# Attention in steps of half a group's queries, with the row maxima of one step at a time

### What is the reference?

```python
qh, kh, vh = heads(x @ Wq), heads(latent_kv @ W_up_k), heads(latent_kv @ W_up_v)
scores = einsum('bhqd,bhkd->bhqk', qh, kh) * scale
decay = exp(-0.0001 * abs(idx[:, None] - idx[None, :]))
attn = softmax(clip(clip(scores) * decay), axis=-1)
out = einsum('bhqk,bhkd->bhqd', attn, vh)
...
x = layernorm(x + out @ Wo)     # then an expert layer, linear attention, a gated MLP, an expert layer
```

### Which lines change?

A group is done in two steps of 512 queries each. A score unit covers one tile of 128 keys and two heads x 512 queries instead of one head x 1024. The maxima are found, split, turned and stored one step at a time; the keys' side of the stack holds minus ones, so they are not negated. GpSimd splits them, the turned maxima land in a slot of the score ring, ScalarE copies them, and eight stores of one head each put them into the stack. 16 wide row units stand before the loop instead of 32. ScalarE and GpSimd no longer wait for all stores of the parts before the loop; GpSimd sets stack 2's rows in the middle of the first step. Row units are issued at 1.81 a score unit, nine ahead. The order is one flat list for all groups.

```diff
-TWO_ONES = float(np.array([0x3F803F80], np.uint32).view(np.float32)[0])
+MINUS_ONES = float(np.array([0xBF80BF80], np.uint32).view(np.float32)[0])
-RESERVE = 13
-NEG_AFTER = 5
-EARLY = 6
-TURN_AT = 1
-JUDGE_AT = 22
+ROWS_AHEAD = 9
+ROWS_PER_UNIT = 1.81
+NEG_AFTER = 3
+PV_AFTER = 2
+JUDGE_AT = 6
...
+        NS, NR = 2 * NG, SB * GH
+        ST, QT = SB // 2, S // 4
...
+        parts = [...
+                 [bf16_parts(spare[:, PARTS:2 * PARTS]), bf16_parts(spare[:, 0:PARTS])]]
+        weights_of = [whole[i // 2][:, i % 2 * 2 * S:(i % 2 + 1) * 2 * S].rearrange("p (h c) -> p h c", h=GH) for i in range(4)]
...
+        for step in range(NS):
+            for tile in range(SB):
+                units += [Unit(step, "tile", tile, j) for j in range(GH // 2)]
+                if tile % 2 and tile // ST == step % 2:
+                    units.append(Unit(step, "late", tile // 2, 0))
+        per_step = len(units) // NS
+        def planned():
+            plan, ring, found, waiting = [], 0, 0, []
+            rows, due = list(range(NR, NG * 2 * NR)), 0.0
...
+            for _ in range(2):
+                row()
+            plan.append(("high", 0, ring))
+            ring, found, ends = ring + 1, 1, {}
+            while len(rows) > NR * (NS - 1) - ROWS_AHEAD:
+                row()
+            for at, unit in enumerate(units):
+                if at % per_step == 0:
+                    while rows and rows[0] < (unit.step + 1) * NR:
+                        row()
+                        ends[rows[0] // NR - 1 if rows else NS - 1] = at
+                for step in range(found, NS):
+                    if step * NR + NR <= (rows[0] if rows else NS * NR) and (
+                            step == unit.step or at >= ends.setdefault(step, at) + NEG_AFTER):
+                        plan.append(("high", step, ring))
+                        ring, found = ring + 1, step + 1
+                plan.append(("unit", unit, ring))
+                ring += 1
+                where = at % per_step
+                for kind, when in (("out", 6), ("turn", 8), ("finish", 9)):
+                    if where == when and unit.step:
+                        plan.append((kind, unit.step - 1, None))
...
+                if unit.g + 2 < NG:
+                    plan.append(("load", unit.g + 2, at % (2 * per_step)))
+                if unit.kind == "late":
+                    waiting.append((at + PV_AFTER + 1, ("late", unit, 0)))
+                elif unit.pair == GH // 2 - 1:
+                    waiting += [(at + PV_AFTER + k, ("weigh", unit, k)) for k in range(2)]
+                due += ROWS_PER_UNIT
...
+        def store_high(eng, step):
+            rows = NPART * ST
+            for half in range(2):
+                for h in range(GH):
+                    eng.dma_start(stack[step // 2 % 3][KR:KR + NPART, half, 0, h, step % 2 * HALF:(step % 2 + 1) * HALF]
+                                  .rearrange("k (t c) -> k t c", c=P),
+                                  high_rows[step % 2][h * rows:(h + 1) * rows, :]).then_inc(high_in[step % 2], 16)
+        def split_maxima(eng, step):
+            base, top_of = step * 4, highest[step % 2]
+            eng.wait_ge(high_found, step + 1)
+            if step:
+                eng.wait_ge(scored, high_ring[step - 1] + 1)
+            eng.tensor_copy(high_parts[:, :, 0, :], top_of[:, :, :]).then_inc(high_split, 1)
+            ...
...  SyncE
-                def store_neg(g):
-                    sp.wait_ge(neg_copied, g.n + 1)
-                    for half in range(2):
-                        sp.dma_start(stack[g.third][KR:KR + NPART, half, 0, :, :]...
+                ring = 0
+                for kind, what, n in plan:
+                    if kind == "unit":
+                        ring = n
+                    elif kind == "load":
+                        load(what, n, ring)
+                    elif kind == "high" and what:
+                        sp.wait_ge(exped, n + 1)
+                        store_high(sp, what)
...  TensorE
+                def free(ring):
+                    if ring < 2:
+                        pe.wait_ge(row_done, NR)
+                    else:
+                        pe.wait_ge(exped, ring - 1)
+                def turn_high(step, ring):
+                    free(ring)
+                    pe.wait_ge(high_split, 4 * (step + 1))
+                    pe.transpose(score[ring % 2][0:GH * NPART * ST, 0:P // 2].bitcast(BF16),
+                                 high_parts[:, :, :, :], ident_b[:, :]).then_inc(scored, 1)
+                def score_unit(u, ring):
+                    third, begin = u.g % 3, u.side * HALF
+                    if u.kind == "tile" and u.tile == 0 and u.pair == 0:
+                        pe.wait_ge(stacks_in[1][third], (u.g // 3 + 1) * LOADS * 16)
+                        pe.wait_ge(high_in[u.side], (u.g + 1) * HIGHS * 16)
+                    free(ring)
+                    ...
+                            h = GH // 2 * u.pair + k
+                                    last = by_columns(out[:, k * HALF + a - begin:k * HALF + b - begin],
+                                                      stack[third][0:KX, half, 1, h, at:at + P], stack[third][0:KX, half, 0, h, a:b])
...  ScalarE
-            act.wait_ge(stored[0], 6 * 16)
-            act.wait_ge(stored[1], 12 * 16)
+            for n in range(2):
+                for k in range(NPART):
+                    act.wait_ge(kept[n][k], 16)
+            act.wait_ge(part[0][2], 4)
+            act.wait_ge(part[1][2], 4)
+                def copy_high(step, ring):
+                    act.wait_ge(scored, ring + 1)
+                    ...
+                    act.copy(high_rows[step % 2][:, :], score[ring % 2][0:GH * NPART * ST, 0:P // 2].bitcast(BF16)).then_inc(exped, 1)
...  GpSimd
-            pool.wait_ge(stored[0], 6 * 16)
-            pool.wait_ge(stored[1], 12 * 16)
-            pool.memset(stack[2][64:96, :, 1, :, :].bitcast(F32), TWO_ONES).then_inc(rows_set[2], 1)
+                for kind, what, n in plan:
+                    if kind == "unit":
+                        mask(what, n)
+                        if what is units[per_step // 2]:
+                            pool.wait_ge(stored[0], 6 * 16)
+                            pool.wait_ge(stored[1], 12 * 16)
+                            ...
+                            pool.memset(stack[2][64:96, :, 1, :, :].bitcast(F32), MINUS_ONES).then_inc(rows_set[2], 1)
+                    elif kind == "stage":
+                        stage(what)
+                    elif kind == "found" and what:
+                        split_maxima(pool, what)
...  VectorE
-            for n in range(NA // 2):
+            for n in range(NR // 2):
                 ...
                 wide_row_unit(n)
+                maxima(0)
+                split_maxima(dve, 0)
```

More of the change, by code:

```diff
@@ L218, in attention @@
         block = ctx.enter_context(nc.Block())
-        units = []
[L223 to L290, removed]
+        class Unit:
+            def __init__(self, step, kind, tile, pair):
+                self.step, self.kind, self.tile, self.pair = step, kind, tile, pair
+                self.g, self.side = step // 2, step % 2
+                self.diagonal = kind == "tile" and tile // ST == self.side
+                self.turn = step * SB + tile if kind == "tile" else self.g * ST + tile
@@ new lines, in attention, with row @@
+        units = []
+        for step in range(NS):
[7 more added lines that the diff above has]
+            rows, due = list(range(NR, NG * 2 * NR)), 0.0
+            def row():
+                n = rows.pop(0)
+                plan.append(("row", n, None))
+                if n % NR == NR - 1:
+                    plan.append(("found", n // NR, None))
+            for _ in range(2):
[20 more added lines that the diff above has]
+                        plan.append((kind, unit.step - 1, None))
+                if where == 9 and unit.side and unit.g + 1 < NG:
+                    plan.append(("stage", unit.g + 1, None))
+                if unit.g + 2 < NG:
[5 more added lines that the diff above has]
+                due += ROWS_PER_UNIT
+                if rows and due >= 1:
+                    row()
+                    due -= 1
+                waiting.sort(key=lambda i: i[0])
+                for _ in range(2):
+                    if waiting and waiting[0][0] <= at and (_ == 0 or waiting[0][0] < at):
+                        plan.append(waiting.pop(0)[1])
+                while rows and due >= 1:
+                    row()
+                    due -= 1
+            plan += [step for _, step in waiting]
+            return plan + [(kind, NS - 1, None) for kind in ("out", "turn", "finish")]
@@ new lines, in attention @@
+        plan = planned()
+        ring_of = {unit: ring for kind, unit, ring in plan if kind == "unit"}
+        high_ring = {step: ring for kind, step, ring in plan if kind == "high"}
```

(213 more changed lines are left out.)

168 lines of the change are left out of this document (31 added, 137 removed).

### Where does the old version spend its time?

The page is one execution under the profiler, slowest core; times in us unless marked ns, Lnnn a source line. Parts: engine busy times, 40 slices in busy tenths (PEclk is TensorE's granted clock), DMA queues, the critical chain, the costliest instruction groups (busy, mean ns, idle before and its releaser), DMA issues. The chain is left out here.

```text
span 1004.5 us, 25642 instructions
## 1 busy us (share of the span) xinstructions
PE 789.1 (79%) x10829; PEld 469.1 (47%) x10829; DVE 637.1 (63%) x1890; ACT 466.4 (46%) x689; POOL 223.2 (22%) x236
## 2 busy tenths in 40 slices
PE   6376999999999999999634958999994993137980
PEld 3001555555555555554523844666662561125760
DVE  2787779998979998960261252777776445742435
ACT  4521677776877687779431363343341312001223
POOL 2972121212121212112106434000000000034331
PEclk9555799999999999999856887999998895557995
DMA  5562213141313131000291016400000001001004
GB/s 177 146 189 79 64 30 70 31 73 31 77 27 74 26 78 19 3 5 4 78 290 43 23 57 226 142 2 2 1 2 4 1 0 42 0 19 34 24 27 129
DMA packets 46230, 58.95 MB, mean 59 GB/s; under 512 B 7541, under 2 KB 24894, under 8 KB 46113
## 3 DMA queue, kind: packets, MB, share of 16 engines
q1 hardware_dynamic: 42992, 51.47, 19.4%
q0 software_dynamic: 2304, 4.59, 1.7%
q10 hardware_dynamic: 816, 1.23, 0.4%
HBM read 42.07 MB, written 14.94 MB: 57 GB/s over the span
## 5 line engine op out<-in xcount | busy, mean ns | idle before, releaser
L818 DVE CUSTOM_DVE_ANT_0 junk<-row,rest 128x512 bf16<-128x512 f32 x448 | 294.3, 691 | 36.3 <-PE row L416 35.5
L638 ACT ACTIVATE prob<-score 128x1024 f32<-128x1024 f32 x256 | 253.0, 1027 | 86.8 <-PE score L416 86.4
L416 PE MATMUL score<-stack 75*32 75x128 bf16 (+3 forms) x3840 | 179.9, 298 | 9.0 <-ACT prob_late L642 7.2
L416 PE MATMUL row<-stack 72*32 72x512 bf16 x1792 | 179.6, 391 | 2.8 <-DVE top L818 1.7
L504 PE MATMUL out_ps<-prob,v_aug 128*32 128x256 f32 x2048 | 153.0, 383 | 0.0
L416 PEld LDWEIGHTS score<-stack 75*32 75x32 bf16 x3840 | 86.9, 97 | 78.9 <-ACT prob_late L642 16.8
L719 POOL TENSOR_SCALAR_AFFINE_SELECT prob<-prob 128x512 f32<-128x512 f32 x64 | 40.6, 634 | 271.9 <-ACT prob L638 271.9
L1371 PE MATMUL up_ps<-rows_t,up_w 128*128 128x320 f32 (+1 forms) x192 | 65.5, 471 | 15.5 <-ACT o_src L1430 7.1
L416 PEld LDWEIGHTS row<-stack 72*32 72x32 bf16 x1792 | 47.7, 95 | 62.6 <-DVE top L818 48.3
L504 PEld LDWEIGHTS out_ps<-prob,v_aug 128*32 128x32 f32 x2048 | 61.5, 112 | 30.6 <-issue 1.9
L1896 PE MATMUL outs<-vm_w,mixed 128*64 128x256 f32 x512 | 61.7, 381 | 1.8 <-issue 1.8
(11 more groups left out here) (307 smaller groups left out, 1128.4 us busy)
## 6 DMA issues: line engine op xcount, KB each, us to landing
stack<-parts_dram SPq DMA_DIRECT2D x288, 64.0 KB
parts_dram<-prob SPq DMA_DIRECT2D x12, 256.0 KB, 7.2
parts_dram<-stack SPq DMA_DIRECT2D x12, 256.0 KB, 4.0
results<-empty SPq DMA_DIRECT2D x12, 256.0 KB, 3.1
up_w<-in_L_ffn_w_dram SPq DMA_DIRECT2D x1, 2048.0 KB, 10.4
rows<-x_tok SPq DMA_DIRECT2D x8, 256.0 KB, 3.3
rows_in<-results SPq DMA_DIRECT2D x8, 256.0 KB, 4.6
up_w<-in_L_ffn_wg_dram SPq DMA_DIRECT2D x1, 2048.0 KB, 11.8
```

The source lines that it names most:

```text
L416: last = pe.matmul(out[c:c + 32, :], keys[:, c:c + 32], queries, start=True, stop=True)
L638: act.activation(prob[tile % 2][:, h, :], score[n % 2][:, :], ACT.Exp).then_inc(exped, 1)
L818: dve.tensor_tensor_reduce(junk[:, n % 2, :], row[:, n % 2, :], rest[:, at:at + HALF], 1.0, LOWEST, ALU.mult, ALU.max, top[:, 0, h, tile, ...
```

### What were the times without the change?

| | |
|---|---|
| time, median of 3 runs | 1006.85 us (1000.6 to 1006.98) |
| the profiled execution | 1005.96 us, span 1004.5 us |
| TensorE busy over the span | 789.1 us (79%) |
| VectorE, ScalarE, GpSimd busy | 637.1, 466.4, 223.2 us |
| 50 to 100 us | TensorE busy 34.26 us of 50, VectorE 41.94, GpSimd 25.70, granted clock 0.50 |
| 100 to 400 us | TensorE busy 97.03, 97.45, 97.41 us of each 100, VectorE 84.06, 86.35, 91.94, ScalarE 70.13, 73.89, 72.37; granted clock 0.94, 1.00, 1.00 |
| TensorE waiting in 95 to 490 us | for exponentials of the late part 7.2 us, for late masks 2.2, for the output's copy 1.3, for row maxima 1.1 |

### Faster or slower?

Change in run time: +5.4%.

The changed kernel takes 1058.39 us (median of 10 runs, 1050.55 to 1063.25), the kernel before 1004.68 us in the same session: 1.0541 times as long, 95% interval 1.0506 to 1.0575. The profiled execution took 1055.87 us, span 1054.4 us.

What follows compares the result with a forecast made beforehand. The prediction took TensorE to bound the attention stage. It listed -17, +7, -1.5, +7 and -5 us, stated their sum as -13.5 us, and expected 994 us, with 978 to 1008 holding it 8 times in 10.

Steps and rivals of the forecast that it cites:

- That TensorE is the limit of the loop: Attention stage: TensorE is the limit, busy 97% of 100 to 400 us, while the other engines have slack.
- the new path of the maxima: Each step: maxima cross GpSimd, TensorE, ScalarE and eight stores; estimated +0.5 us a step over 15 steps, +7 us.
- The way to the other side: Score ring and store queue: every step stalls 2 us or more, +16 us, 1023 us; slower by over 1% had 0.13.
- The start, 17 us earlier: Before the loop: 16 of 32 wide row units leave, first score unit near 78 instead of 95.6 us, -17 us.
- The added narrow rows (+7): Dense part: 32 narrow row units more, +7 us.
- the shorter end (-1.5): End of the attention stage: the last step is half as long to copy and turn, -1.5 us.
- the steadier loop (-5): Loop: even rows and VectorE rid of splitting and copy take about 0.8 us off each 50.4 us group, -5 us.

### Why was the prediction right or wrong?

The change made the kernel 54 us slower (1058.39 against 1004.68 us); forecast was 994 us, 978 to 1008. The main cause: the maxima of each step go into the stack by eight stores that are issued one behind the other, about 0.74 us each, so a step's first score unit can begin only 7.4 us after ScalarE's copy, while the order of the work left two to four score units behind the turn in the steps where TensorE waited. TensorE, which sets the pace, stood idle at the first score units of the steps for 39 us in all, and came back at 1.2 GHz or fell to it soon after. The longest of these waits, 10.1 us in step 1, is mostly another matter: sixteen loads stood before the stores on the queue, and with two stores 8.0 us of it stayed. With two stores in place of eight the kernel took 995.15 us, with the eight stores kept and the turn made earlier (row units 18 ahead instead of 9) 994.80 us, with both 990.82 us, beside 1002.37 us for the kernel before.

- **That TensorE is the limit of the loop, so that a stall of it lengthens the kernel: right, and priced too mildly.** Each of the nine longer waits cost twice. Row units of 0.39 us took 0.67 us behind the wait of step 3, until the clock rose again. With throwaway matmuls in the waits of steps 1 to 9 the kernel took 1032.47 us, some 26 us less; in the traces the loop itself shortened by 18.5 us. The clock's part is thus 18 to 26 us. The Trainium skill, "TensorE: Matmul & The Clock Gate", section "HAM oscillation — how this bites in real kernels", describes a kernel whose tiles wait for DMAs and start each tile at half rate again; this trace agrees in kind, with 0.80 to 0.92 of the full clock in the busy windows behind the waits of steps 1 to 9 and 1.00 from 394.5 us on, where all waits but one of 1.61 us are under 1 us.
- **"I estimate +0.5 us a step over 15 steps, +7 us" for the new path of the maxima: this is the step that failed.** It measured 39 us of idle time from step 1 on, 8 of them in step 1 that stayed with two stores, and 18 to 26 us of clock. The half microsecond a step was taken from no row, and the two to four score units behind the turn were named and not compared with the time of the stores. The kernel before shows two stores in 1.78 us, 0.89 each, so eight are about 7 us, against two units of 1.4 us: the numbers for the right sum stood in the rows.
- **The way to the other side** (every step stalls 2 us or more, since the turn takes a score slot and the stores queue behind loads, 1023 us) had the right place and a wrong mechanism. The score slot cost next to nothing: TensorE waited 1.9 us in all for exponentials before score units. Loads ahead of the stores mattered in step 1 alone; the delay was 7.37 us in steps with loads and 7.32 us in the last one without any. Its 33 us of stalls are near the 39 measured; that is luck, as the mechanism was another. The low clock was not in its sum, which is most of the 35 us by which it ended short.
- **The start, 17 us earlier: right in kind, 11.5 us in size.** The first score unit came at 84.16 us instead of 78. GpSimd was done by 71 us, as forecast. The first step's eight stores went out on ScalarE's queue, and from copy to score unit it took 9.1 us, where the kernel before took 4.6 (90.99 to 95.63). And the wide row units ended at 73.4 us, not 65.5: the judging of the limits, moved forward into GpSimd's work, held VectorE from 51.8 to 62.4 us instead of 1.3 us.
- **The added narrow rows (+7), the shorter end (-1.5) and the steadier loop (-5): not measured one by one.** The rows agree with the first: at full clock the next unit starts 0.22 us after a row unit (177.93 to 178.15), which is 7.0 us for 32. With two stores and the turn made earlier the loop took 393.9 us (86.19 to 480.1) against 393.3 before, with one wait of 5.9 us left in it, although it holds more row units. So its net gain is none: what the wait and the low clock behind it cost, the rest of the change gave back. In the two profiled executions, 14.4 us apart, 9.4 us are the earlier first score unit (86.19 against 95.63 us) and 5.6 us lie behind the loop, where nothing was changed; the medians of the runs side by side are 11.6 us apart.
- **The sum.** The five terms, -17, +7, -1.5, +7 and -5, add up to -9.5 and not to the stated -13.5, so that the forecast by its own terms was 997 us. Against 54 us the slip changes nothing.

The gain at the start was thus real and smaller than forecast, and the loop gave none. That the kernel without most of the waits reached 990.82 us, near the forecast 994, is in part luck: its start gained 7.6 us less than forecast (9.4 instead of 17), which a sum with other errors hides, and 5.6 of the 14.4 us between the two profiled executions lie in stages that the change does not touch.

### What carries over to other kernels?

Count the DMAs of a hand-over, not its bytes: multiply their number by the queue time of one, add the landing, and compare that with the work which the order leaves between producer and consumer. Either fewer stores or an earlier producer is enough. A wait on the engine that sets the pace should be priced with the slow stretch behind it, which here was worth half to two thirds of the wait itself (18 to 26 us beside 39).

### What did the runs show of the hardware?

- A store of 3 KB from SBUF to SBUF held SyncE's queue 0.70 to 0.93 us, and so did one of 24 KB before (0.70 to 0.96 us), while a load of 64 KB from memory took 0.34 us of it (16 in 5.52 us). TensorE's score unit began about 1.2 us after the queue was done with the last of eight, where no loads had just gone out before them (4.1 us where sixteen had). The Trainium skill, "DMA: Bandwidth & Descriptors", section "Issuing engines are not separate DMA queues", says that the time on the sequencer to start a DMA is usually small relative to the DMA itself; here it was, for eight stores in a row, 5.92 of the 7.4 us from copy to use.
- TensorE left a wait of 4.75 us at 1.2 GHz and stayed there for 6.4 us (184.80 to 191.15). Behind waits of 2.09 us (step 8) and 3.41 us (step 6) the first matmuls still ran at full speed (0.61 us), and row units behind the latter took 0.68 us from 281.13 us on, 1.3 us after TensorE had started again: the fall can come after the wait. The 20 us that follow each of the two had 0.92 of the clock.
- VectorE's tiny operations on one to two numbers took 1.52 to 2.37 us beside GpSimd's large tensor operations, and 0.15 us in the kernel before, from 75.80 us on, where GpSimd was idle. Of these tiny operations only those with two tensors from SBUF were held; the ones with a constant took 0.14 us as ever. The timeline after:

```profile
53.42 2.15 DVE L829 TENSOR_TENSOR limits<-limits 1x2 f32<-1x2 f32 x1
55.52 4.63 POOL L694 TENSOR_TENSOR stack<-o_src,v_aug 128x1024 f32<-128x1024 f32 x2
55.60 2.26 DVE L831 TENSOR_TENSOR limits<-limits 1x1 f32<-1x1 f32 x1
...
60.20 0.14 DVE L834 TENSOR_SCALAR limits<-limits 1x1 f32<-1x1 f32 x1
```

The Trainium skill, "SBUF — State Buffer", section "SBUF: two separate sides", has the two engines share one pair of ports, which a VectorE operation with two inputs from SBUF and a GpSimd operation that reads SBUF cannot hold at once. The trace agrees: the operations of 53.42 and 57.79 us end at 55.57 and 60.16 us, as GpSimd's runs of two end at 55.55 and 60.15.
